# Cross-attention with row maxima: the three maximum products of a row tile in a run, and the key copies on ScalarE

**Profiler page.** The page is one execution under the profiler, slowest core; times in us unless marked ns, Lnnn a source line. Parts: engine busy times, 40 slices in busy tenths (PEclk is TensorE's granted clock), DMA queues, the critical chain, the costliest instruction groups (busy, mean ns, idle before and its releaser), DMA issues. The chain is left out here.

```text
span 519.7 us, 13808 instructions; the slowest of 8 cores (511.0 to 519.7 us)
## 1 busy us (share of the span) xinstructions
PE 443.6 (85%) x5222; PEld 326.9 (63%) x5222; DVE 332.4 (64%) x980; ACT 303.3 (58%) x692; POOL 155.3 (30%) x151
## 2 busy tenths in 40 slices
PE   1795688998899899989898989999979696699996
PEld 0352466766686666767676767677656454577874
DVE  3888576767854887377738683778744303695663
ACT  0352465885765686458646765678758485463331
POOL 1635461233322523070506050422000040143510
PEclk9996587997999998999899989999989878599999
DMA  9848674177049104750276007900782940000000
GB/s 185 252 111 156 109 127 80 34 141 118 3 110 160 22 3 84 119 90 3 51 136 105 3 7 155 131 2 26 146 123 69 317 122 1 1 1 1 1 0 18
DMA packets 19008, 43.15 MB, mean 83 GB/s; under 512 B 4823, under 2 KB 5879, under 8 KB 18815
## 3 DMA queue, kind: packets, MB, share of 16 engines
q1 hardware_dynamic: 18943, 42.27, 40.9%
HBM read 32.04 MB, written 10.08 MB: 81 GB/s over the span
## 5 line engine op out<-in xcount | busy, mean ns | idle before, releaser
L645 ACT ACTIVATE probs<-scores 128x400 f32<-128x400 f32 (+1 forms) x384 | 177.4, 507 | 83.0 <-PE scores L1060 81.8
L980 PE MATMUL slot<-k_r,Qm 128*128 128x480 f32 (+1 forms) x312 | 142.5, 495 | 13.6 <-DVE mx L744 3.8
L1060 PE MATMUL scores<-Qp,Kp 99*128 99x200 bf16 (+1 forms) x768 | 125.9, 263 | 9.1 <-ACT probs L645 5.2
L740 DVE TENSOR_REDUCE mx<-slot 128x1 f32<-128x484 f32 x104 | 68.4, 658 | 74.6 <-PE slot L980 74.3
L1060 PEld LDWEIGHTS scores<-Qp,Kp 99*128 99x128 bf16 (+1 forms) x768 | 61.0, 106 | 56.8 <-issue 26.5
L1074 PE MATMUL o_ps<-probs,V 128*9 128x100 f32 (+1 forms) x3072 | 91.1, 264 | 0.0
L980 PEld LDWEIGHTS slot<-k_r,Qm 128*128 128x128 f32 x312 | 62.5, 208 | 25.8 <-DVE mx L744 9.6
L1074 PEld LDWEIGHTS o_ps<-probs,V 128*9 128x9 f32 (+1 forms) x3072 | 66.0, 95 | 20.0 <-ACT probs L645 8.4
L625 ACT ACTIVATE over<-slot 128x480 f32<-128x480 f32 x104 | 60.1, 578 | 19.0 <-PE slot L980 18.5
L744 DVE CUSTOM_DVE_ANT_0 over<-slot,over 128x480 f32<-128x480 f32 x104 | 67.8, 651 | 4.7 <-PE slot L980 4.2
L517 POOL TENSOR_TENSOR key_space<-key_space 128x480 f32<-128x480 f32 (+1 forms) x24 | 27.3, 1138 | 111.3 <-DVE key_space L728 111.3
(11 more groups left out here) (236 smaller groups left out, 604.4 us busy)
## 6 DMA issues: line engine op xcount, KB each, us to landing
kscr<-key_space SPq DMA_DIRECT2D x8, 1083.0 KB, 8.2
Kp<-kscr SPq DMA_DIRECT2D x8, 1083.0 KB
Kp<-kscr SPq DMA_DIRECT2D x8, 722.0 KB
expert_space<-in_f_wgu SPq DMA_DIRECT2D x1, 4096.0 KB, 17.2
Kp<-kscr SPq DMA_DIRECT2D x8, 361.0 KB
ctx<-in_ctxT SPq DMA_DIRECT2D x4, 541.5 KB, 15.0
expert_space<-in_f_w SPq DMA_DIRECT2D x1, 2048.0 KB, 19.7
Qp<-qscr SPq DMA_DIRECT2D x8, 150.0 KB
```

The lines of the kernel that those rows point to most:

```text
L645: nc.scalar.activation(probs[0:w, n % NP_], scores[0:w, n % NE, 0:QW], ACT.Exp).then_inc(exped, 1)
L740: now_read(nc.vector.tensor_reduce(mx[:, 0, i:i + 1], src[:, 0:CUT[1]], AX.X, ALU.max), step, kind, n)
L980: last = nc.tensor.matmul(slot[:, 0:CUT[part + 1] - CUT[part]], rounded(Qm[:, j % 2, cols(i // NTH, P)]), rounded(k_r[:, j % 2, CUT[part]: ...
L1060: last = nc.tensor.matmul(scores[0:KW[n], unit % NE, cols(a, 2 * NQ)], Kp[0:ROWS + SH, nb, g, KS[n]:KS[n] + KW[n]], Qp[0:ROWS + SH, nb, co ...
```

**Starting point.**

| what | value |
|---|---|
| median of three (all) | 522.94 us (522.11 to 524.72) |
| the profiled execution, its span on the slowest core | 521.49 us, 519.7 us |
| TensorE busy | 443.6 us, 85% |
| VectorE busy | 332.4 us, 64% |
| ScalarE busy | 303.3 us, 58% |
| GpSimd busy | 155.3 us, 30% |
| spans of the eight cores | 511.0 to 519.7 us |
| granted TensorE clock of the cores | 0.919 to 0.943 |
| TensorE waiting for the last row maxima | 10.7 us in 5 waits |

**Reference program.**

```python
def xattn(query, ctx, Wq, bq, Wk, bk, Wv, bv, Wo, bo):   # 16 heads of 8
    q = heads(query @ Wq + bq); k = heads(ctx @ Wk + bk); v = heads(ctx @ Wv + bv)
    attn = softmax(einsum('bhqd,bhkd->bhqk', q, k) * 8 ** -0.5)
    return merge(einsum('bhqk,bhkd->bhqd', attn, v)) @ Wo + bo

x = x + tanh(g_xattn[0]) * xattn(layernorm(x), ctx, ...)
x = x + tanh(g_ffn[0]) * gated_attention_over_16_experts(layernorm(x))
x = x + tanh(g_xattn[1]) * xattn(layernorm(x), ctx, ...)
x = x + tanh(g_ffn[1]) * mixture_of_8_experts(layernorm(x))
```

**Change tried.** In the table of users, the three products of a row tile get the same unit: M tiles start at units 0, 4, 8, 12, 16, 20, 24, 28 and 33, N tiles at 39, 41, 43 and 45. (Before, single products stood in nearly every unit from 0 to 33, and from 39 to 47.) ScalarE makes the bf16 copy of each third of the keys and the rounded copy of the first two directly after it has evicted the third, with the waits for the store of the keys before and for the row maxima; VectorE keeps the difference that makes the last rounded third, at unit 12.

```diff
 def _slot_users():
     late = MAXES - EARLY
-    users = [(M_START + n * (M_END - M_START) // (late - 1), "M", EARLY + n) for n in range(late)]
-    users += [(N_START + n * (UNITS - N_START) // EARLY, "N", n) for n in range(EARLY)]
+    tiles, first = late // NTH, EARLY // NTH
+    users = [(M_START + tile * (M_END - M_START) // (tiles - 1), "M", EARLY + NTH * tile + n) for tile in range(tiles) for n in range(NTH)]
+    users += [(N_START + tile * (UNITS - N_START) // first, "N", NTH * tile + n) for tile in range(first) for n in range(NTH)]
     return [(kind, i, at) for at, kind, i in sorted([*users, *OTHERS], key=lambda u: u[0])]
...
                     if done is not None:
                         now_read(done, step, kind, i)
+                    if kind == "K":
+                        round_keys(step, j, i)
+
+                def round_keys(step, j, i):
+
+                    third = slice(CUT[i], CUT[i + 1])
+                    wait_read(act, step, "K", i)
+                    if i == 0 and j >= 1:
+                        act.wait_ge(k_out, 16 * j)
+                    nc.scalar.activation(ks[:, 0, third], k32[:, third], ACT.Copy).then_inc(k_hi, 1)
+                    if i != THIRD_OF[DIFF]:
+                        if i == 0 and j >= 2:
+                            act.wait_ge(m_ready, j - 1)
+                        nc.scalar.activation(rounded(k_r[:, j % 2, third]), k32[:, third], ACT.Copy).then_inc(k_round, 1)
...
-                def high_keys(step, i):
-                    j = prep(step)
-                    wait_read(dve, step, "K", i)
-                    if i == 0 and j >= 1:
-                        dve.wait_ge(k_out, 16 * j)
-                    third = slice(CUT[i], CUT[i + 1])
-                    if i == THIRD_OF[DIFF]:
-                        nc.vector.tensor_tensor(rounded(k_r[:, j % 2, third]), k32[:, third], k32[:, CUT[1]:CUT[2]],
-                                                ALU.subtract).then_inc(k_round, 1)
-                    else:
-                        nc.vector.tensor_copy(rounded(k_r[:, j % 2, third]), k32[:, third]).then_inc(k_round, 1)
-                    nc.vector.tensor_copy(ks[:, 0, third], k32[:, third]).then_inc(k_hi, 1)
+                def key_differences(step):
+                    j, third = prep(step), slice(CUT[2], CUT[3])
+                    wait_read(dve, step, "K", 1)
+                    wait_read(dve, step, "K", THIRD_OF[DIFF])
+                    dve.wait_ge(k_round, NTH * j + 2)
+                    nc.vector.tensor_tensor(rounded(k_r[:, j % 2, third]), k32[:, third], k32[:, CUT[1]:CUT[2]],
+                                            ALU.subtract).then_inc(k_round, 1)
...
-                        for i in range(NTH):
-                            if s == key_split_at(step, i) and prep(step) is not None:
-                                high_keys(step, i)
+                        if s == key_split_at(step, THIRD_OF[DIFF]) and prep(step) is not None:
+                            key_differences(step)
```

**Outcome.** The edit cost 0.77% of the run time.

The changed kernel is slightly slower: 525.5 us (median of 20 executions, 521.9 to 527.9) beside 521.6 us for the kernel before in the same sessions. The ratio is 1.0077, 95% interval 1.0053 to 1.0101. (Medians here are of all executions; the ratios leave out those in which one die was disturbed.) The profiled execution took 525.6 us, its slowest core spans 523.8 us.

The account below looks back on a forecast made before the run. The prediction took TensorE, busy 85% of the span, to bound the main loop. From 522.9 us it took 5 for order and 3 for VectorE's relief, added 3 and 1.5 for ScalarE: 519.4, predicted 519.5 us, 8 in 10 between 512 and 528.

Parts of the forecast that it names:

- The sum: Whole kernel: 522.9 - 5 + 3 + 1.5 - 3 = 519.4 us, from order, exponentials' delay, prologue keys and VectorE's relief.
- 5 us off for the new order: Main loop, TensorE: products in runs cost 0.22 us each after the first, at most 15 us saved, 5 kept.
- 3 us for VectorE's relief: VectorE loses 16 us of copies; its slow reads hold slots, so relieving it should return 3 us.
- 4.5 us for ScalarE: ScalarE gains the copies: 3 us charged for later exponentials in six steps, 1.5 us for later prologue keys.
- The prologue's charge: Prologue: the keys come about 1.5 us later, charged at 1.5 us.
- The strongest way to a slower kernel: ScalarE waits for the last keys' store, halting exponentials and TensorE: 3 us more in three steps, about 530 us; slower 0.27.
- The exponentials' delay: After units 5 and 6 the next exponential comes about 1.2 us later; charged 0.5 us in six steps, 3 us.
- The durations: Lone product 0.30 us until the next score, two 0.52, each further 0.22; ScalarE's eviction of the same third 0.66 us.

**Why the prediction was wrong.**

**The sum treated the two parts as independent; that step failed.** It took 5 us off for the new order and 3 us for VectorE's relief and added 4.5 us for ScalarE, 3.5 us off in all. Measured were 525.5 us, a ratio of 1.0077 (1.0053 to 1.0101), inside the range of 512 to 528 but on the other side of the kernel before. With the new order alone the kernel took 521.5 us (0.998, interval 0.995 to 1.0009), with the copies' new place alone 520.1 us (0.9937, 0.9904 to 0.997). By these ratios the two gains together would make the kernel 0.8% faster, about 4 us; it became 0.8% slower. (That the 4 us lie near the 3.5 us of the sum is luck: the order was put at -5 us and gave about -1, not to be told from none, the place at +1.5 and gave about -3.) In the third to sixth steps together, medians over the cores, the order alone saved 2.3 of 213.1 us and the place alone 5.4 us; both together lost 0.6 us. Part of these differences is the granted clock. At equal clock the third step took 54.70 us before, 54.26 with the order alone, 53.35 with the place alone and 54.88 with both (cores at 0.97), and in the sixth step, at 1.00 on all cores, the differences are -0.7, -1.2 and +0.2 of 49.5 us. In each of these two steps both together are 2.0 us above the sum of the single effects.

Both parts remove the same waits, those of TensorE for slots held by VectorE's reductions (2.2 us in the sixth step, 0.2 us after either change), and that can be gained once. What each brings stays: with ScalarE busy copying, the third product of a run stands 1.0 us for a slot that ScalarE has still to read, and with the products in runs TensorE stands 0.8 us for the last maxima and 0.8 us for the inputs of small products. On the cores compared, TensorE's waits in the sixth step are 2.9 us before, 2.5 with the order alone, 2.2 with the place alone and 3.5 with both.

**The main cause of the outcome** has thus two halves. In the prologue and the first step ScalarE's copies put the kernel 3.2 us behind (the third step starts at 153.7 us instead of 150.5): with the first three passes' copies back on VectorE, and nothing else, the kernel took 522.8 us, ratio 1.0000 (0.9975 to 1.0024). And the third to sixth steps, which repay 5.4 us when the order is the old one, repay nothing under the new: with those three passes on VectorE and the old order the kernel took 514.6 us, ratio 0.9871 (0.9843 to 0.99).

**The prologue's charge was too small.** It was set at 1.5 us, for keys that come later. The copies of the first passes do run in the prologue, from 15.8 us on in the profiled core, and the first exponential came 2.1 us later (61.9 instead of 59.8; 62.3 with the place alone). Not only the keys were late: four copies of 0.6 us stand in ScalarE's queue ahead of the eviction of the transposed queries, at 18.44 instead of 15.92 us, and the last third of the keys waits behind that on TensorE. With the second and third pass's copies back on VectorE the ratio was 1.0055 (1.0028 to 1.0083); with the first pass's back too it was 1.0000 (0.9975 to 1.0024). The sum also started from 522.9 us, the median of three executions, where 20 give 521.6.

**The strongest way to a slower kernel was named rightly and priced too high.** It was ScalarE's wait for the store of the last keys, with 3 us in each of three steps and about 530 us. It came with weight twice on the profiled core, once in the prologue (2.8 us) and once in the first step, where ScalarE stood 5.07 us and TensorE, three scores ahead as forecast, 4.29 us for exponentials. TensorE's idle time in the first step went from 3.9 to 8.2 us (medians of the cores). But with the second and third pass's copies, and so both these waits, handed back to VectorE that idle time was 4.6 us, and the kernel still took 525.2 us: TensorE was busy 39.4 us in the step instead of 37.5 (granted clock 0.89 and 0.91), and the step became only 1.5 us shorter.

**The exponentials' delay**, 0.5 us in each of six steps, 3 us in all, was looked for in the wrong place: in the third to sixth steps no wait of TensorE for an exponential is listed on any core. It stood 4.2 us, in four waits of about 1.1 us, at the slot that ScalarE reads late, one in each of these steps.

**The durations held.** A lone product takes 0.30 us until the next score, a run of three 0.75 us, as the timeline after shows (241.98 to 242.73):

```profile
241.85 0.34 PE L1069 MATMUL scores<-Qp,Kp 99*128 99x200 bf16 x2
241.98 0.91 PE L989 MATMUL slot<-k_r,Qm 128*128 128x480 f32 x3
242.73 0.35 PE L1069 MATMUL scores<-Qp,Kp 99*128 99x200 bf16 x2
```

That is 0.22 us for each further product, the figure of the prediction. TensorE's busy time in the sixth step fell from 46.49 to 46.02 us with the order alone, but to 46.09 with the place alone too, so that the 5 us kept for the order's own saving on TensorE are not shown. A copy on ScalarE was put at up to 0.66 us and took 0.588 to 0.604 us. The Trainium skill's page "VectorE: DVE Perf Modes", in its section on the TRN2 errata, gives `224 + FD/Accel` cycles at 1.2 GHz for ScalarE from SBUF to SBUF (FD the elements in the free dimension, Accel a perf-mode multiplier); with a multiplier of 1 that makes an estimate of 0.587 us for 480 elements. The trace agrees for the rounded copies, 0.588 us in the median; the bf16 copies took 0.604 us.

What stays open: of the 2.3 us by which, on the cores compared, both together exceed the sum of the two single effects in the sixth step, 1.7 us are waits; the other 0.5 us or so are TensorE's busy time, which falls by 0.4 or 0.5 us under either part and not twice, for a reason that no run shows. Nor is it shown why, with the order alone, four of the eight cores took 49.0 to 49.5 us for this step and four 48.6. That the new wait for ScalarE costs time was tried by itself: in the kernel with the new order and the first three passes' copies on VectorE, moving the other passes' copies of the first two thirds from units 5 and 6 to units 8 and 9 returned 0.7 us of that step (49.75 to 49.08 us).

**What to carry to other kernels.**

Two changes that each relieve the same wait do not add up: before summing them, list the waits that each would end by their releasers, and count a wait once but the new waits of both. When work moves to another in-order engine, look at what stands behind it in that queue, above all in the prologue, where nothing runs ahead to hide it; a copy of 0.6 us ahead of a small eviction on the path costs its whole length. And the length of a wait in the trace is not yet its cost: here handing back a wait of 5 us returned about 1 to 1.5 us, as TensorE had stood at other waits in that step before, and as its busy time changed with its idle time.

**What the runs showed of the hardware.**

TensorE's granted clock differed between the same steps of different kernels and cores, and that hides or feigns differences of a microsecond. In the fourth step of the kernel before, stretches of 2 us on core 6 (us; length, then busy time of PE, PEld, DVE, ACT and POOL, then PEclk, DMA share and GB/s):

```profile
248.00:250.00 2.00, 0.88 (x18) 0.47 (x9) 2.00 (x5) 1.53 (x4) 1.80 (x3) 1.00 0.03 8
250.00:252.00 2.00, 1.23 (x5) 0.66 (x5) 1.83 (x10) 0.72 (x2) 0.58 (x1) 0.77 0.00 0
252.00:254.00 2.00, 2.00 (x36) 1.62 (x36) 1.97 (x3) 0.35 (x1) 2.00 (x3) 0.50 0.00 0
254.00:256.00 2.00, 2.00 (x16) 1.61 (x14) 1.07 (x4) 1.52 (x4) 1.50 (x2) 0.88 0.04 10
```

In the first two stretches TensorE was busy 0.88 and 1.23 us of 2: it waited 1.90 us, until 250.78, for the last row maxima. Then the granted clock stood at 0.50, that is 1.2 GHz instead of 2.4, for about 3.4 us. The third step of this kernel took 54.70 us on the four cores where the clock of the step was 0.97 and 53.80 us on the four where it was 1.00. The fourth step was at 0.97 on all its eight cores, and at 1.00 on seven of eight of the changed kernel, whose TensorE waits for the same maxima as long (2.0 us), so that the wait alone does not tell when the clock falls. The sixth step, at 1.00 on every core, was the place to compare.
